# The token embedding's bias added by POOL instead of DVE for units 9 to 15

**Profile.** How to read it: one execution, slowest core, us unless ns; L and a number is a source line. 1 busy time by engine, 2 the same in 40 slices (tenths; PEclk the granted TensorE clock), 3 DMA queues, 4 the chain that set the end, 5 groups by cost and what they waited for, 6 DMA issues and landing times.

```text
span 319.5 us, 9805 instructions
## 1 busy us (share of the span) xinstructions
PE 276.4 (86%) x2923; PEld 229.9 (72%) x2923; DVE 269.5 (84%) x949; ACT 214.6 (67%) x671; POOL 203.9 (64%) x230
## 2 busy tenths in 40 slices
PE   3789999999999999698799999999999999997000
PEld 2356776766767776443789999999999999996000
DVE  7679999999999999953699999999888888886084
ACT  2557888888888876432567878787878787875000
POOL 6877787655555666675566667666577777777200
PEclk9999999999999999979999999999999999999655
DMA  3676766556555112225815432233332333200399
GB/s 88 216 277 206 278 239 192 192 186 204 186 183 185 50 52 60 70 82 110 325 41 124 110 99 61 55 89 99 80 89 66 93 86 86 74 7 1 110 392 285
DMA packets 33922, 43.37 MB, mean 136 GB/s; under 512 B 6545, under 2 KB 27298, under 8 KB 31952
## 3 DMA queue, kind: packets, MB, share of 16 engines
q10 hardware_dynamic: 5712, 18.09, 16.2%
q1 hardware_dynamic: 21872, 11.89, 14.7%
q0 software_dynamic: 6288, 12.78, 12.1%
HBM read 27.87 MB, written 14.78 MB: 133 GB/s over the span
## 4 chain that ended last, share of the span: by engine, by line
PE 60%; DVE 26%; issue 6%; DMA 3%; ACT 2%; ACTq 1%; POOLq 1%; POOL 1%; DVEq 0%
PE bank L1484 13%; PE sc_all L1464 12%; PE sc_all L1468 12%; DVE work L883 3%; PE sc_all L1232 3%; PE bank L1448 3%; DVE st L840 2%; PE sc_all L1251 2%; DMA wgu_sb<-expert_rows 2%; DVE work L854 2%; PE bank L1299 2%; PE bank L1274 2%; DVE aog L903 2%; PE bank L1304 2%; DVE h L918 1%
## 5 line engine op out<-in xcount | busy, mean ns | idle before, releaser
L527 POOL DMA_INDIRECT expert_rows<-work x95 | 99.7, 1049 | 41.2 <-issue 23.8
L486 POOL DMA_INDIRECT dispatched_rows<-rr,slot x64 | 63.8, 997 | 38.9 <-DVE slot L989 22.3
L1176 DVE SCALAR_TENSOR_TENSOR work<-sc_all,wcur,work 128x128 f32<-128x128 f32 x190 | 57.9, 346 | 17.3 <-PE sc_all L1468 15.4
L719 ACT ACTIVATE work<-sc_all,wcur 128x128 f32<-128x128 f32 x190 | 59.3, 363 | 4.6 <-PE sc_all L1464 2.5
L1484 PE MATMUL bank<-wd_sb,work 128*128 x380 | 58.4, 276 | 2.0 <-DVE work L1176 2.0
L1464 PE MATMUL sc_all<-work,wcur 128*128 128x128 f32 x380 | 58.0, 275 | 1.8 <-DVE wcur L1167 1.8
L1468 PE MATMUL sc_all<-work,wcur 128*128 128x128 f32 x380 | 58.0, 275 | 0.0
L726 ACT ACTIVATE work<-bank,work 128x128 f32<-128x128 f32 x95 | 34.9, 367 | 28.7 <-PE bank L1484 28.7
L1484 PEld LDWEIGHTS bank<-wd_sb,work 128*128 128x128 f32 x380 | 50.0, 192 | 2.9 <-issue 2.9
L1464 PEld LDWEIGHTS sc_all<-work,wcur 128*128 128x128 f32 x380 | 50.0, 192 | 2.0 <-issue 2.0
L1468 PEld LDWEIGHTS sc_all<-work,wcur 128*128 128x128 f32 x380 | 50.1, 192 | 0.0
(11 more groups left out here) (200 smaller groups left out, 503.3 us busy)
## 6 DMA issues: line engine op xcount, KB each, us to landing
wgu_sb<-wgu ACTq DMA_DIRECT2D x8, 1032.0 KB
work<-dispatched_rows SPq DMA_DIRECT2D x95, 65.0 KB, 1.9
wd_sb<-wd ACTq DMA_DIRECT2D x4, 1024.0 KB
rr<-rr SPq DMA_DIRECT2D x16, 128.0 KB, 2.3
bd_sb<-bd ACTq DMA_DIRECT2D x2, 1024.0 KB, 5.0
wgu_sb<-expert_rows SPq DMA_DIRECT2D x8, 256.0 KB, 7.2
wgu_sb<-expert_rows ACTq DMA_DIRECT2D x8, 256.0 KB, 8.3
expert_rows<-work POOLq DMA_INDIRECT x95, 2.4
```

The lines of the kernel that those rows point to most:

```text
L486: pool.indirect_dma_start(xs_dram, bass.IndirectOffsetOnAxis(ap=slot[:, u % BUFS, k, s:s + 1], axis=0), rr[:, u % BUFS, k, s, :], None).th ...
L527: pool.indirect_dma_start(y_dram, bass.IndirectOffsetOnAxis(ap=xs[:, r, D + 1:D + 2].bitcast(U32), axis=0), ysb[:, j % Y, :], None, bounds ...
L719: nc.scalar.activation(sg[:, r, q * P:(q + 1) * P], g_ps[r][:, q * P:(q + 1) * P], ACT.Silu, bias=wcur[:, j % WB, 2 * FF + q:2 * FF + q + ...
L1176: V.scalar_tensor_tensor(out=hh[:, r, q * P:(q + 1) * P], in0=u_ps[r][:, q * P:(q + 1) * P], scalar=wcur[:, j % WB, 2 * FF + 2 + q:2 * FF ...
```

**Starting point.**

- time, median of 3 runs (lowest, highest): 320.07 us (319.87, 320.17)
- profiled execution, its own time: 321.26 us
- span of the profiled execution: 319.5 us
- busy share of the span: PE, DVE, ACT, POOL: 86%, 84%, 67%, 64%
- DVE busy of 20 us, 50 to 70 / 70 to 90 / 90 to 110 us: 19.93 / 19.90 / 19.90 us
- PE busy of the same stretches: 19.38 / 19.59 / 19.38 us
- POOL busy of the same stretches: 12.42 / 11.28 / 12.08 us
- DVE bias adds (line 835): count, median, last start: 16, 413 ns, 103.7 us
- POOL's copy of 128x4 (line 455): shortest, median, longest: 179, 354, 401 ns
- POOL's affine_select of 128x128 float32 (line 439): 293 ns

**Task.**

```
emb = jnp.take(W.T, input_token_ids, axis=0)
h = (emb + b) * sqrt(128)                       # the add of b is what is moved
h = h + attn(layernorm(h))                      # linear attention with decay, 8 heads
probs = softmax(layernorm(h) @ Wgate + bgate);  router_w, sel = top_k(probs, 2)
h = h + sum over the 2 experts of router_w * ((silu(x @ Wg + bg) * (x @ Wu + bu)) @ Wd + bd)
```

**Change tried.**

`embedded(u)` for u = 9 to 15 leaves DVE's stage u and is put on POOL, behind `scatter(u - 9)` and before `token_ids(u - 6)`. `stats1(u)` waits on a new semaphore for those units. The number of gather semaphores stays 16.

```diff
-GATHERS = 16
+GATHERS = UNITS
+BY_POOL = 9
...
@@ gpsimd
+            def embedded(u):
+                if u == BY_POOL:
+                    pool.wait_ge(rows_in, 16)
+                pool.wait_ge(emb_in[u], 16 * U)
+                pool.tensor_tensor(seqs(u), seqs(u), rows_sb[:, None, ROW_TOKB:ROW_TOKB + D].broadcast_to([P, U, D]),
+                                   ALU.add).then_inc(late_e_ready, 1)
...
                 scatter(u)
+                if u + BY_POOL < UNITS:
+                    embedded(u + BY_POOL)
...
@@ vector
             def stats1(u):
-                dve.wait_ge(e_ready, u + 1)
+                if u < BY_POOL:
+                    dve.wait_ge(e_ready, u + 1)
+                else:
+                    dve.wait_ge(late_e_ready, u - BY_POOL + 1)
...
-                if on(0) and t > 0:
+                if 0 < t < BY_POOL:
                     embedded(t)
```

More of the change, by code:

```diff
@@ L255, in build @@
         e_ready = sem("e_ready")
+        late_e_ready = sem("late_e_ready")
         st1_ready = sem("st1_ready")
@@ L443, in gather @@
             def gather(u):
-                if u >= GATHERS:
-                    pool.wait_ge(e_ready, u - GATHERS + 1)
                 for s in range(U):
```

**Effect.** The kernel now needs 0.59% more time.

The changed kernel takes 321.68 us (median of 21 runs, 321.3 to 324.44) against 320.69 us before (21 runs, 319.37 to 322.11). The ratio is 1.0059, 95% interval 1.0043 to 1.0075: slower, by 1.9 us of 320. Both kernels' runs scatter by about 3 us, and the medians alone differ by only 1.0 us, the means by 1.7 us; the text goes by the ratio.

The account below looks back on a forecast made before the run. DVE was taken to set the pace in stages 9 to 15, busy 19.9 of every 20 us. -2.3 + 0.6 + 0.5 = -1.2 us gave 318.9, stated as 319.1 us since losses could be larger; range 317.8 to 321.3.

Parts of the forecast that it names:

- What the removal is worth: Stages 9 to 15: seven bias adds leave DVE, 0.33 us each, so at most 2.3 us leave the path.
- That POOL has room and is not late: POOL is busy about 12 of 20 us; its adds finish more than a stage before `stats1` wants them.
- That POOL and DVE exclude each other: Where DVE reads two SBUF tensors, a 0.6 us POOL add can hold it up; stages 7 and 8 cost 0.6 us.
- Who goes first from stage 9 on: DVE, 0.33 us earlier, starts L918 before POOL's add; only small two-input L976 is held, 0.1 us, five times.
- The strongest case against the forecast: POOL wins the race against L918 each time: six delays of 0.6 us against 2.3 won, 321.4 us; slower got 0.27.
- That all of it reaches the end: Stages after DVE's part of the pipeline only follow, so what is won there should reach the kernel's end.

**Why the prediction was wrong.**

**The main cause of the slowdown.** A POOL add of two SBUF tensors, placed right behind a unit's last dispatch, runs just when DVE has operations that read two SBUF tensors, and holds them up. In the changed kernel the residual add of DVE takes 1.18 to 1.21 us instead of 0.42 in five of seven units; over all seven, DVE loses 5.26 us and saves 2.4, so its part of the pipeline ends 2.85 us late. The same adds, moved to a place where DVE has no such operation under way, made the kernel 2.1 us faster than before (318.01 us, ratio 0.9933).

**What the removal is worth: right.** The forecast took 0.33 us of DVE time for each of seven bias adds, 2.3 us, on the path. With all seven adds left out a stage took about 7.15 us instead of 7.49, DVE was 2.40 us earlier, and the kernel took 318.08 us, ratio 0.9931, by the ratio 2.2 us less than before.

**That POOL has room and is not late: right.** POOL's adds, even in the quiet place ahead of the dispatch, cost nothing by their length: with them there the time was that of no adds at all (318.01 and 318.08 us).

**That POOL and DVE exclude each other: right, with sizes too small.** It was read from a POOL copy of four elements per partition that lasted until DVE's two-input operation ended. POOL's add was estimated at 0.6 us and takes 0.74. Of the first two adds, in stages 7 and 8, one was to cost 0.6 us and the other nothing; the first, of unit 9, cost 0.52 and the second 0.84. The first is no sure cost: with seven such adds put on POOL and all of DVE's kept, the first held nobody and the other six cost 0.73 us each.

**Who goes first from stage 9 on: the step that failed.** The forecast said that DVE, 0.33 us earlier, would start its residual add first and keep POOL waiting, so that only a small operation behind it would be held, 0.1 us, five times. DVE's residual add did start first by the records (65.22 against 65.40), and DVE was nevertheless the one that waited: 0.76 to 0.79 us each, 3.9 us in all for the 0.5 of the forecast. POOL's four-element copy had shown that POOL can be kept waiting; it could not show what a long POOL instruction does to DVE, since it reads almost nothing. The strongest case against the forecast that it named, six hold-ups of DVE's residual add by 0.6 us each and 321.4 us, is in the main what happened (five of the residual add alone, one shared with the product before it); a slower kernel got 27% and should have had the larger share, as the margin in the order was 0.14 us between records of two engines, one of which is rough.

The Trainium skill, "SBUF — State Buffer", section "Who interferes with whom", says that a DVE instruction with two SBUF inputs contends with a GpSimd instruction that reads SBUF and not with one that only writes it. The runs agree: a hold-up of 0.73 us per add (324.89 us in all), and none per memset of 0.81 us (319.85 us, ratio 0.9994).

The same page of the Trainium skill says in its section "Summary: rules for kernel authors" that of two such instructions the second to issue blocks until the first has finished. The records do not agree with that in full. DVE's residual add, recorded 0.18 us before POOL's, was the one that waited, though a start on POOL is rough. Clearer is the add that came in the middle of the 128x512 product: both lost, the product 0.25 to 0.32 us and the next DVE operation about 0.5, and POOL's add took 1.09 to 1.23 us instead of 0.74. In what order the two engines are granted their reads stays open.

**That all of it reaches the end: in part, and the agreement in time is partly luck.** Of the loss, 2.85 us at the end of DVE's part, the time shows 1.9 (ratio 1.0059). The kernel with seven memsets on POOL has DVE's timing of before and was profiled at the full clock up to its expert stage. Against it the changed kernel starts its expert stage 2.7 us late, its last expert matmul is 2.4 late, POOL's last dispatch 2.0 and the span 1.7 (319.8 for 318.1).

The gain did not simply pass through either. With the adds in the quiet place DVE is 2.3 us ahead of the kernel with the memsets, but the expert stage starts only 0.8 us earlier (149.91 for 150.68). In that profile the granted clock averages 0.66 from 135 to 140 us, and seven keep-busy matmuls take 2.84 us instead of 1.51 (in the first row the granted clock is the third number from the end):

```profile
135.00:140.00 5.00, 4.96 (x28) 2.54 (x27) 2.77 (x19) 1.80 (x6) 3.58 (x6) 0.66 0.23 72
```

```profile
136.29 2.84 PE sc_all L1246 x7
```

After that 1.1 us come back, and the span is 1.9 us shorter (316.2 for 318.1). So a loss to the clock and a gain in the expert stage, neither of them forecast, nearly cancel.

That later gain is not the work of POOL's adds. The changed kernel, the one without any of the seven adds and the one with the quiet place all have it (1.0 to 1.3 us), and all three show the same expert stage: a dispatch takes 1004 to 1014 ns and DVE's weight copy 527 to 529. Where DVE keeps its adds there is no such gain: before, with seven adds on POOL in addition and with the memsets a dispatch takes 1049 ns and the copy 485 to 490, and the 5.2 us by which the additional adds delay the start of the expert stage are 5.1 in the span. Why is open.

**What to carry to other kernels.**

Work moved from DVE to POOL can cost DVE time where a POOL instruction that reads SBUF overlaps a DVE operation with two SBUF inputs; here the moved adds cost 0.52 to 0.84 us each and freed 0.33. It was measured for an add of 0.7 us; POOL's four-element copy left the same DVE operations at their 0.68 and 0.42 us. Before such a move, mark the DVE operations with two SBUF inputs in the steady stage and place the POOL instruction, by a semaphore, in a stretch that has only reductions, statistics and operations that read PSUM. When two engines compete and the order hangs on a tenth of a microsecond between their records, price both orders and give the worse one an even chance.

**What the runs showed of the hardware that was not expected.**

- DVE can be held up in an operation that its record shows as started: 1.21 us for 0.42, with POOL's add recorded 0.18 us later and no longer than elsewhere (0.74 us).
- POOL's records may be late. For unit 9, DVE's 128x4 multiply took 0.69 us, from 50.06 to 50.75, instead of 0.17, while POOL's add is recorded only from 50.63 on. The likeliest reading, argued and not shown, is that the add was at its reads before its record begins.
- The changed kernel's 21 runs fall into two groups: 13 from 321.3 to 321.93 us, with mean granted clocks of 0.963 to 0.969, and 8 from 323.06 to 324.44, with 0.951 to 0.963. A clock drop such as the one between 130 and 140 us in the profile of before, where the keep-busy matmuls took 1.5 us longer, is of the size of that gap (1.9 us between the means of the groups); that it is the cause was not tested.
